# Two-layer graph network: the softmax weights of two edge classes combined on GpSimd instead of VectorE, and seven idle products instead of five ahead of the tile loop

### What is the reference?

```python
feat = jnp.concatenate([n_f[edge_src], n_f[edge_dst]], axis=1)
e_hh = jax.nn.relu(feat[:E_HH] @ W_hh + b_hh)              # 128 edges
e_oo = jax.nn.relu(feat[E_HH:E_HH + E_OO] @ W_oo + b_oo)   # 640 edges
e_ho = jax.nn.relu(feat[E_HH + E_OO:] @ W_ho + b_ho)       # 7424 edges
logit = (jnp.concatenate([e_hh, e_oo, e_ho], axis=0) @ W_a + b_a)[:, 0]
m = jax.ops.segment_max(logit, edge_dst, num_segments=N)
ex = jnp.exp(logit - m[edge_dst])
den = jax.ops.segment_sum(ex, edge_dst, num_segments=N)
alpha = ex / den[edge_dst]
z_f = jax.ops.segment_sum(alpha[:, None] * n_f[edge_src], edge_dst, num_segments=N)
nf2 = jnp.concatenate([n_f, z_f], axis=1)
h_new = jax.nn.relu(nf2[:NH] @ W_hn + b_hn)
o_new = jax.nn.relu(nf2[NH:] @ W_on + b_on)
...
x = _layernorm(x + gnn_layer(x, ...))     # 256 x 1024
x = _layernorm(x + attention_layer(x, ...))
```

### Which lines change?

GpSimd does the multiply and the add of the static classes, between the one-hots of the mixed tiles and the marks of tile 8. It waits for ScalarE's two exponentials (`static1`). VectorE does neither, and waits for the new semaphore `static_made` before it uses the sum after the loop. TensorE makes seven idle products ahead of the loop instead of five.

```diff
+        static_made = sem("static_made")
...
             for r in range(NM):
                 mixed_onehots(r)
+            pool.wait_ge(act_step, act_at("static1"))
+            static_logs, static_counts = (T[:, 0:2, :, :].rearrange("p k h n -> p (k h n)") for T in (S_log, S_cnt))
+            link(ga.tensor_tensor(static_logs, static_logs, static_counts, ALU.mult))
+            ga.tensor_tensor(S_log[:, 0, :, :], S_log[:, 0, :, :], S_log[:, 1, :, :], ALU.add).then_inc(static_made, 1)
             for t in range(U, NL, 2):
                 ends(t)
...
             low_quarter(B_tab, G1, 6, 2, 4, 0, D // 2)
-            dve.wait_ge(act_step, act_at("static1"))
-            link(v.tensor_tensor(S_log[:, 0:2, :, :].rearrange("p k h n -> p (k h n)"),
-                                 S_log[:, 0:2, :, :].rearrange("p k h n -> p (k h n)"),
-                                 S_cnt[:, 0:2, :, :].rearrange("p k h n -> p (k h n)"), ALU.mult))
             low_quarter(B_tab, G1, 8, 2, 4, D // 2, D // 2)
             stage("hoB_lo")
-            link(v.tensor_tensor(S_log[:, 0, :, :], S_log[:, 0, :, :], S_log[:, 1, :, :], ALU.add))
...
             low(UX - 2)
+            dve.wait_ge(static_made, 1)
             for h in range(2):
...
-            for _ in range(5):
+            for _ in range(7):
                 mm(bank(2), xT_hi[:, 0, 0:P], flat(xT_hi, 0, 2), start=True, stop=True, skip_group_check=True)
             for t in range(NL):
```

### What did one profiled run look like?

One profiled execution on the slowest core, in us unless ns is written; L12 is line 12 of the kernel. 1 busy time (PEld: TensorE's weight loads), 2 busy tenths in 40 slices (PEclk: granted clock), 3 DMA queues, 4 the chain that ended last, 5 costly groups with the idle time before them and its releaser, 6 DMA issues.

```text
span 335.3 us, 4498 instructions
## 1 busy us (share of the span) xinstructions
PE 316.2 (94%) x1438; PEld 243.4 (73%) x1438; DVE 280.9 (84%) x415; ACT 188.2 (56%) x286; POOL 125.3 (37%) x127
## 2 busy tenths in 40 slices
PE   8999999999999999889899999999999999999970
PEld 8778877776664678658788878888787686788730
DVE  0998999998969989979899899889888977883644
ACT  3764594323016336777786687656248676841355
POOL 4200032058000492727998799794000300005000
PEclk9999999999999999979999999999999999999996
DMA  6999599969998999311713332004697997000003
GB/s 219 401 406 411 201 334 368 355 244 203 278 360 297 379 419 410 158 63 22 167 64 65 64 127 97 31 26 102 195 368 230 344 394 283 3 1 0 2 1 125
DMA packets 19351, 68.86 MB, mean 205 GB/s; under 512 B 2413, under 2 KB 2413, under 8 KB 19329
## 3 DMA queue, kind: packets, MB, share of 16 engines
q1 hardware_dynamic: 13536, 50.07, 39.8%
q0 software_dynamic: 3232, 12.41, 13.7%
q10 hardware_dynamic: 2560, 6.10, 5.4%
HBM read 63.31 MB, written 5.26 MB: 205 GB/s over the span
## 4 chain that ended last, share of the span: by engine, by line
PE 48%; DVE 37%; DMA 5%; ACT 5%; issue 4%; POOL 0%; DVEq 0%; POOLq 0%; ACTq 0%
DVE ps L1179 10%; PE ps L1550 9%; PE ps L1673 7%; PE ps L1382 7%; PE ps L1431 6%; DVE W_lo L912 6%; PE ps L1602 6%; DMA W_raw<-in_L_gnn_W_oo_dram 5%; PE ps L1610 2%; DVE tile_val L931 2%; PE ps L1705 2%; PE ps L1637 2%; PE ps L1559 2%; DVE B_tab L1110 2%; PE ps L1415 1%
## 5 line engine op out<-in xcount | busy, mean ns | idle before, releaser
L581 ACT CAST W_hi<-W_raw 128x1024 fp32r<-128x1024 f32 x62 | 63.0, 1047 | 48.4 <-DMA W_raw<-in_L_gnn_W_ho_dram 25.1
L1179 DVE SCALAR_TENSOR_TENSOR ps<-ps,wa_bc 128x1024 f32<-128x1024 f32 x58 | 69.2, 1252 | 5.7 <-PE ps L1550 5.7
L912 DVE TENSOR_TENSOR W_lo<-W_raw,W_hi 128x1024 fp32r<-128x1024 f32 x54 | 66.0, 1255 | 6.4 <-ACT W_hi L581 4.0
L1382 PE MATMUL ps<-W_hi,xT_hi 128*128 128x512 f32 x112 | 45.8, 409 | 0.8 <-DVE W_lo L912 0.8
L1550 PE MATMUL ps<-A_tab,oh 128*128 x116 | 42.5, 448 | 3.0 <-DVE ps L1179 3.0
L1382 PE MATMUL ps<-W_lo,xT_hi 128*128 128x512 f32 x112 | 43.7, 390 | 0.0
L1550 PE MATMUL ps<-B_tab,oh 128*128 x116 | 37.4, 404 | 1.7 <-DVEq L905 1.7
L1382 PE MATMUL ps<-W_hi,xT_lo 128*128 128x512 f32 x112 | 34.6, 390 | 0.0
L487 POOL TENSOR_SCALAR sc<-sc 128x256 f32<-128x256 f32 x29 | 28.4, 978 | 2.6
L1431 PE MATMUL ps<-W_raw,hh_x 128*128 128x512 f32 x64 | 28.2, 594 | 0.0
L1550 PEld LDWEIGHTS ps<-B_tab,oh 128*128 128x128 f32 x116 | 22.2, 192 | 7.0 <-issue 2.2
(11 more groups left out here) (333 smaller groups left out, 643.2 us busy)
## 6 DMA issues: line engine op xcount, KB each, us to landing
W_raw<-in_L_gnn_W_ho_dram SPq DMA_DIRECT2D x8, 1024.0 KB, 7.8
W_raw<-in_L_gnn_W_hh_dram SPq DMA_DIRECT2D x8, 1024.0 KB, 8.9
W_raw<-in_L_gnn_W_hn_dram SPq DMA_DIRECT2D x8, 1024.0 KB, 5.6
W_raw<-in_L_gnn_W_on_dram SPq DMA_DIRECT2D x8, 1024.0 KB, 6.8
W_raw<-in_L_gnn_W_oo_dram SPq DMA_DIRECT2D x7, 1024.0 KB, 12.2
W_raw<-in_L_gnn_W_dram SPq DMA_DIRECT2D x4, 1024.0 KB, 7.1
table_scratch<-tabs ACTq DMA_DIRECT2D x2, 1024.0 KB, 6.7
key_rows<-key_rows_scratch POOLq DMA_DIRECT2D x1, 1792.0 KB, 13.1
```

Source lines behind the costliest of these rows:

```text
L581: sa.copy(halves(n)[0], W_raw[:, n // 2 % NS, n % 2, :]).then_inc(hi_made, 1)
L912: v.tensor_tensor(lo, W_raw[:, n // 2 % NS, n % 2, :], hi.bitcast(F32), ALU.subtract).then_inc(lo_made, 1)
L1179: v.scalar_tensor_tensor(acc, acc, 0.0, wa_bc[:], ALU.max, ALU.mult, accum_out=keys[:, t, 2:3]).then_inc(reduced, 1)
L1382: ins = mm(acc[:, m * D + f:m * D + f + 512], x_part(n - first, m), W[:, f:f + 512], start=(n == first and x_part is hi and W is W1), stop ...
```

### How long did it take before?

| | |
|---|---|
| time, median of 3 runs | 337.24 us (336.33 to 338.43) |
| profiled execution: its own time | 337.25 us |
| its span in the trace | 335.3 us |
| mean granted TensorE clock | 0.985 |
| TensorE busy | 316.2 us (94%) |
| VectorE busy | 280.9 us (84%) |
| ScalarE busy | 188.2 us (56%) |
| GpSimd busy | 125.3 us (37%) |
| chain that ended last | PE 48%, DVE 37%, DMA 5%, ACT 5%, issue 4% |
| L1168, multiply of the static classes on VectorE | 128x1024 f32, 1.23 us from 140.32 us |
| L1173, add of the static classes on VectorE | 128x512 f32, 0.69 us from 143.14 us |
| L1179, first reduction of a tile on VectorE | from 144.03 us, idle 0.20 us before it for TensorE |

### What was expected?

Where the change acts, VectorE was taken to lead with TensorE waiting for it. Early low halves 0.6 us plus clock 0.7 us gave 1.3 us, so 335.9 us, between 334.8 and 337.4.

### What happened to the run time?

New time over old: 0.9967, so close to no change.

| | before | after |
|---|---|---|
| median time | 337.77 us (17 runs, 336.24 to 338.81) | 336.57 us (17 runs, 335.45 to 337.10) |
| ratio of the times | | 0.9967, 95% interval 0.9956 to 0.9978 |
| profiled execution: its own time, its span | 337.25 us, 335.3 us | 336.14 us, 334.1 us |
| mean granted clock of the profiled execution | 0.985 | 0.993 |
| VectorE busy | 280.9 us | 279.0 us |

The runs of before in this table were taken together with those of after. The ratio of 0.9967 makes the kernel 0.33% faster, which is 1.1 us; the two medians lie 1.2 us apart.

The account below looks back on a forecast made before the run.

Parts of the forecast that it names:

- The early low halves: Ahead of the first target-table product: without VectorE's multiply the last two low halves start at 140.95 instead of 141.58, 0.6 us.
- The clock: TensorE over ten microseconds from 145 us: about half of at most 1.4 us comes back, 0.7 us; all or nothing possible.
- The bound: TensorE granted 0.86 of full speed over ten microseconds from 145 us, so at most 1.4 us was lost there.
- TensorE's idle stretch: Ahead of the first target-table product: the idle 1.74 us shrinks to about 0.6 us.
- The two idle products: Ahead of the loop: about 0.28 us each, moving the first gather's source half some 0.5 us into idle time, no cost.
- The add: On VectorE, 0.69 us: it ended before the first tile's products did, so moving it gives nothing more.
- GpSimd, forecast to have room: Behind the one-hots: multiply 2.38 us and add near 1.2 us, 3.6 us together, fit its 7.2 us wait; no tile waits.
- The feared case: GpSimd's work, slowed to twice its length, delays tile 8's marks and the scatters; clock stays low; time about 338.3 us.

### Why was the prediction right?

The kernel was predicted to win 1.3 us, 335.9 us from a base of 337.24 us; it won 1.1 us (ratio 0.9967). Its median of 336.57 us lies 0.7 us above the forecast time, and most of that is the base: the 337.24 us were a median of 3 executions, and 17 executions of the kernel before, taken together with those of after, had 337.77 us. The main cause of the gain: VectorE's multiply stood ahead of the last two low halves of the target table, for which the first tile waits, and with it on GpSimd the whole tile loop starts 0.60 us earlier. The rest is TensorE's clock, which in the kernel before fell to half in the first tiles in some executions. Positions below are counted from the two zero products that TensorE makes ahead of the loop, in one trace of each kernel. How the steps came out:

- **The early low halves, forecast 0.6 us.** The multiply takes 1.23 us, but without it the low halves next wait for ScalarE's cast, so only part of it was expected. That held: the first product from the target table comes at 3.56 us after and at 4.16 us before, and VectorE waits 0.70 us for the cast. With the multiply moved and no idle products at all, the clock fell as before and the reduction of the fifth tile still came 0.56 us earlier. With the clock full in all of twelve executions each, the kernel with the multiply moved (five idle products) had a mean of 336.48 us and the one with only the two products added 336.99 us, a difference of 0.5 us.
- **The clock, forecast 0.7 us out of at most 1.4 us.** In the two traces the fall is there before and gone after, and that is worth 0.88 us: the reduction of the fifth tile comes at 11.39 us before and 9.91 us after, less the 0.60 us. With the two products alone, which leave the first product from the target table where it was, it came 0.87 us earlier. The bound was read from 145 us on and left out the microsecond before: by the granted clock from 144 to 148 us, 0.31 + 0.50 + 0.50 + 0.40 = 1.71 us were lost, so about half of what TensorE lost reached the loop. But the trace of before is one in which the clock fell, and that isn't so in each execution. Of 35 executions of the kernel before, 15 had a mean granted clock of 0.986 or less, with a median of 337.97 us, and 20 had 0.988 or more, with 336.98 us. If the 1.0 us between them is the clock's, it is 15/35 x 1.0 = 0.4 us on the average, and 0.6 + 0.4 = 1.0 us is near the measured 1.1 us. This 0.4 us is an estimate and not shown: where the clock fell in executions without a trace isn't known, and within the twelve executions without idle products, the nine of low and the three of full clock did not differ in time. The forecast took half of its bound without a reason for the half, so that the sum came within 0.2 us is in part luck.
- **What keeps the clock up.** TensorE's idle stretch ahead of the first product from the target table was 1.74 us before and was expected near 0.6 us; it is 0.69 us, and none of the 17 executions of the kernel after had a mean clock under 0.988. The runs show that this needed only one part of the change. With the multiply moved alone the stretch was 1.13 us, with the products alone 1.29 us, and in both the mean clock stayed at 0.988 or above in 12 of 12 executions. With the multiply moved and no products it was 2.29 us, and in 9 of 12 executions the mean clock was 0.987 or less. The two added products are therefore not behind the gain of the whole change: the reduction of the fifth tile comes 9.94 us from the zero products without them and 9.91 us with them. The prediction had left open which part would bring the clock back. The length of one idle stretch does not settle it alone: with VectorE's two operations put behind the low halves, TensorE idled 0.69 us and then, two tiles on, 1.70 us, nearly the 1.74 us of before, and the clock stayed full in the trace and at 0.988 or above in 12 of 12 executions. The Trainium skill (TensorE: Matmul & The Clock Gate, "What's actually happening") says that the clock follows how busy TensorE has lately been and has only two settings; by that rule, the traces agree, with 0.50 and 1.00 wherever a whole microsecond lies at one level. It also says there that the same kernel can differ from run to run, as the 15 of 35 do here.
- **The two idle products, forecast to cost nothing.** They took 1.88 - 1.42 = 0.46 us and moved the source half of the first gather into idle time; with them alone the first product from the target table did not move.
- **The add, forecast to give nothing.** In the trace of before, VectorE waited 0.20 us for the first tile's products behind it, so it was off the path.
- **GpSimd, forecast to have room.** Its multiply took 2.39 us and its add 1.30 us, against 2.38 and 1.2 forecast, and it still waited 3.00 us for TensorE before its marks for the ninth tile. The feared case, in which GpSimd's work delays the tiles, did not come. The Trainium skill (GPSIMD Engine Reference, "4.1 Engine selection") puts two-input elementwise work on GpSimd at about twice VectorE's time; the trace agrees, with 2.39 us against 1.23 us.
- **Reordering on VectorE alone.** With both operations kept on VectorE but put behind the last low halves (seven idle products, clock full), the first reduction started 1.33 us later than with them on GpSimd, and the kernel took 337.55 us, ratio 1.0009 (0.9990 to 1.0027): no gain. This only moves the multiply's 1.23 us from ahead of the first product from the target table to ahead of the first reduction. It is the one other place on VectorE that was tried. Right behind the loop VectorE waits 1.42 us for TensorE, and the result is used only after that; what the two operations, 1.92 us together, would have cost there was not measured, so the runs don't show that the gain needs GpSimd.

### What carries over to other kernels?

When work is taken off the engine that leads, look for what its next instruction waits for: here a multiply of 1.23 us was worth 0.60 us, because a cast on another engine was ready only that late. Put such work where an engine has a long wait behind it and its result is needed late. A short fall of TensorE's clock behind an idle stretch may happen in only some executions, so one trace can over- or understate it: set the mean clock of many executions beside it. A wait that hangs on when a DMA lands can do the same: here one of 0.78 us behind the loop came in four of six traces.

### What did the runs show of the hardware?

An idle stretch of 1.74 us ahead of the loop was followed by the lower clock in the profiled execution, though not, by the mean clocks, in most of the 35 executions; with one of 2.29 us it was so in 9 of 12, and with 0.69, 1.13 or 1.29 us in none. With 0.69 us ahead of the loop and 1.70 us two tiles into it, it was so in none of 12 either.

VectorE's multiply also slowed GpSimd. In the kernel before, a one-hot of GpSimd that began while VectorE multiplied (140.32 to 141.55 us) took 1.50 us, and one that began beside VectorE's add (143.14 to 143.83 us) took 1.41 us:

```profile
140.83 1.50 POOL L506 TENSOR_SCALAR S_log<-irow,mixed_key 128x256 f32<-128x256 f32 x1
...
143.21 1.41 POOL L506 TENSOR_SCALAR S_cnt<-irow,mixed_key 128x256 f32<-128x256 f32 x1
```

In the kernel after the same two took 0.92 us each:

```profile
141.08 0.92 POOL L507 TENSOR_SCALAR S_log<-irow,mixed_key 128x256 f32<-128x256 f32 x1
...
142.88 0.92 POOL L507 TENSOR_SCALAR S_cnt<-irow,mixed_key 128x256 f32<-128x256 f32 x1
```

So the move gave GpSimd back 0.58 + 0.49 = 1.07 us of the 3.69 us that it took on. The slow one-hots go with VectorE's two operations. They took 1.50 and 1.41 us again with the two idle products alone. With the two operations put behind the low halves, the earlier one-hot took 0.92 us and the later one, which now began beside the multiply, 1.94 us; VectorE's add behind it took 0.85 instead of 0.69 us:

```profile
142.27 1.94 POOL L506 TENSOR_SCALAR S_cnt<-irow,mixed_key 128x256 f32<-128x256 f32 x1
...
143.46 0.85 DVE L1173 TENSOR_TENSOR S_log<-S_log 128x512 f32<-128x512 f32 x1
```

In all these cases the one-hot ended 0.78 to 0.79 us after the end of the VectorE operation beside which it began. The Trainium skill (SBUF — State Buffer, "SBUF: two separate sides") says that VectorE, with two inputs from SBUF, and a GpSimd operation that reads SBUF exclude each other for the length of an instruction; by that rule, the traces agree for GpSimd behind VectorE: 0.92 us became 1.50 us beside the multiply, and 0.92 us again without it. The other way about they agree only in part. The add of 0.85 us began while the one-hot was under way and ended 0.10 us behind it. Behind the loop, in each of the six traces, one subtraction of VectorE with two inputs from SBUF took 2.06 us instead of 1.22 us beside a GpSimd instruction of 2.87 to 3.73 us, and ended before that did.
